# Strassen from step 3 instead of step 5 in a recurrent block with a feed-forward gate, with the weight copies and the sums of weights made earlier

### What is the reference?

```python
xn = layernorm(x)                                  # x: 8 x 8192 x 1024, one sequence a core
Bu = einsum('ph,blh->blp', (B_re + 1j*B_im) * gamma[:, None], xn)
xs = associative_scan(x_t = Lambda * x_(t-1) + Bu_t)     # complex, along the sequence
s  = einsum('hp,blp->blh', C_re + 1j*C_im, xs).real + D * xn
g  = silu(relu(xn @ W1 + b1) @ W2 + b2)            # 1024 -> 4096 -> 1024
out = x + s * g
```

### What was edited?

The products of Strassen begin at step 3 instead of 5. Every weight chunk's bf16 copy is stored in step 0 or 1 (odd places in step 0, even ones in step 1) instead of in steps 0 to 9, so a chunk is cast once or twice and loaded as bf16 after that. The ring has 6 slots from the start; its sixth is taken out for the pieces from the start of step 2 to the first Strassen chunk of step 3. The 12 pieces are loaded and stored by GpSimd's queue, behind its last casting load: 8 in step 2, one after each `state`, and 4 in step 3, after the first four.

```diff
--- before.py
+++ after.py
@@
-K0 = 5
-FIRST_PREP = K0 - 2
+K0 = 3
@@
-FIRST_FAST = NCH * K0
 SLOTS = 6
-RING = 5
+WORK_FROM = INDEX[(K0 - 1, "B", 0)]
+WORK_TO = INDEX[(K0, "V2", 0)]
 
 SLOT, BEFORE = [], []
-_last = {}
+_free, _last = list(range(SLOTS)), {}
 for _n in range(N_ALL):
-    if _n < FIRST_FAST:
-        _s = _n % RING
-    else:
-        _j = (_n - FIRST_FAST) % SLOTS
-        _s = RING if _j == 0 else (FIRST_FAST + _j - 1) % RING
+    if _n == WORK_FROM:
+        _free.remove(SLOTS - 1)
+    if _n == WORK_TO:
+        _free.insert(0, SLOTS - 1)
+    _s = _free.pop(0)
+    _free.append(_s)
     SLOT.append(_s)
     BEFORE.append(_last.get(_s))
     _last[_s] = _n
-
-KEEP_STEP = {}
-for _i, _s in enumerate([6, 7, 7, 8, 8, 9, 9, 6, 8, 7, 5, 9]):
-    KEEP_STEP[ORDER[_i]] = _s
-for _i, _s in enumerate([0, 1, 1, 2, 0, 1, 2, 2]):
-    KEEP_STEP[("W2", _i)] = _s
-for _i, _s in enumerate([2, 2, 3, 3]):
-    KEEP_STEP[("C", _i)] = _s
+WORK_AFTER = max(n for n in range(WORK_FROM) if SLOT[n] == SLOTS - 1)
+
+KEEP_STEP = {c: 1 - i % 2 for i, c in enumerate(ORDER)}
@@
-LOAD_AT = {(FIRST_PREP + p // 6, 3 * (p % 6) + 3): p for p in range(PIECES)}
-STORE_AT = {(FIRST_PREP + p // 6, 3 * (p % 6) + 5): p for p in range(PIECES)}
@@ sync_program, load
-                if n == FIRST_FAST:
+                if n == WORK_TO:
                     eng.wait_ge(d_sums, 32 * PIECES)
@@ sync_program, loop over n
-            if (k, c) in LOAD_AT:
-                load_piece(LOAD_AT[(k, c)])
-            if (k, c) in STORE_AT:
-                store_piece(STORE_AT[(k, c)])
             if not is_cast(n):
                 load(n)
-            if n >= RING - 1 and is_kept(n - RING + 1):
-                keep(n - RING + 1)
+            if n >= SLOTS - 1 and is_kept(n - SLOTS + 1):
+                keep(n - SLOTS + 1)
@@ load_piece and store_piece go from sync_program to gpsimd_program
         def load_piece(p):
             g = p // 4
             if p > 0:
                 eng.wait_ge(d_sums, 32 * p)
+            else:
+                eng.wait_ge(*consumed(WORK_AFTER))
+                if is_kept(WORK_AFTER):
+                    eng.wait_ge(*kept(WORK_AFTER))
...
@@ gpsimd_program, behind its loop of casting loads
+        for p in range(PIECES):
+            load_piece(p)
+            store_piece(p)
@@ vector_program
-            first = 6 * (k - FIRST_PREP)
-            pieces = range(first, first + 6) if FIRST_PREP <= k < K0 else ()
             for m in range(CH):
...
                 state(k, m)
-                if pieces and m in (0, 1, 2, 4, 6):
-                    piece(pieces[(0, 1, 2, 4, 6).index(m)])
+                if k == K0 - 1:
+                    piece(m)
+                if k == K0 and m < PIECES - CH:
+                    piece(CH + m)
...
             ln_stats(k + 1)
-            if pieces:
-                piece(pieces[5])
```

More of the change, by code:

```diff
@@ L169, in build_program @@
     xTf = xT.bitcast(F32)
-    work = ring[RING]
+    work = ring[SLOTS - 1]
     PS = es.enter_context(nc.psum_tensor("PS", [128, 4096], F32))
@@ L326, in load @@
             eng.dma_start(ring[SLOT[n]][:, :], src).then_inc(d_w[SLOT[n]], 16)
[L328 to L347, removed]
         for tb in range(TB):
@@ L393, in gpsimd_program, with load_piece, store_piece @@
     def gpsimd_program(eng):
+        def load_piece(p):
+            g = p // 4
+            if p > 0:
+                eng.wait_ge(d_sums, 32 * p)
+            else:
+                eng.wait_ge(*consumed(WORK_AFTER))
+                if is_kept(WORK_AFTER):
+                    eng.wait_ge(*kept(WORK_AFTER))
+            for c in (("W2", g), ("W2", 4 + g), ("W2", 6 + g), ("W2", 2 + g)) if g < 2 else \
+                    (("C", 0), ("C", 2), ("C", 3), ("C", 1)):
+                eng.wait_ge(*kept(first_kept(c)))
+            eng.dma_start(bass.AP(work, 0, [[4096, 128], [1024, 4], [1, 1024]]),
+                          bass.AP(wb_d.ap().tensor, (12 + 4 * g) * 128 * 4096 + (p % 4) * 1024,
+                                  [[4096, 128], [128 * 4096, 4], [1, 1024]])).then_inc(d_piece, 16)
+        def store_piece(p):
+            g = p // 4
+            eng.wait_ge(v_piece, p + 1)
+            eng.dma_start(bass.AP(wt_d.ap().tensor, 4 * g * 128 * 4096 + (p % 4) * 1024,
+                                  [[4096, 128], [128 * 4096, 3], [1, 1024]]),
+                          bass.AP(work, 1024, [[4096, 128], [1024, 3], [1, 1024]])
+                          ).then_inc(d_sums, 16)
+            eng.dma_start(bass.AP(wt_d.ap().tensor, (4 * g + 3) * 128 * 4096 + (p % 4) * 1024,
+                                  [[4096, 128], [1, 1024]]), tq[:, :]).then_inc(d_sums, 16)
         eng.memset(pq[:, 0:128], 1.0).then_inc(p_id, 1)
@@ L405, in gpsimd_program @@
                     eng.wait_ge(*kept(BEFORE[n]))
-            if n == FIRST_FAST:
-                eng.wait_ge(d_sums, 32 * PIECES)
             eng.dma_start(ring[SLOT[n]][:, :],
```

### What did one profiled run look like?

How to read it: one execution, slowest core, us unless ns; L and a number is a source line. 1 busy time by engine, 2 the same in 40 slices (tenths; PEclk the granted TensorE clock), 3 DMA queues, 4 the chain that set the end, 5 groups by cost and what they waited for, 6 DMA issues and landing times.

```text
span 2747.7 us, 36348 instructions; the slowest of 8 cores (2712.2 to 2747.7 us)
## 1 busy us (share of the span) xinstructions
PE 2619.9 (95%) x12272; PEld 1190.8 (43%) x12272; DVE 2089.5 (76%) x2886; ACT 905.7 (33%) x1260; POOL 71.8 (3%) x140
## 2 busy tenths in 40 slices
PE   7999999997697899999999999999999999999997
PEld 3444444443243344444444444444444444444443
DVE  7967549356664789696977969798896969789695
ACT  4222213131122133434334243433334343343432
POOL 0000000000000000000000000000000000000000
PEclk9988899998899999999999999999999999999999
DMA  9999789997878798998989988867758586776855
GB/s 169 198 171 185 169 149 212 205 179 229 229 151 238 229 184 265 237 249 276 204 302 222 302 276 258 297 225 254 271 210 279 199 299 219 268 254 222 268 182 201
DMA packets 111972, 627.34 MB, mean 228 GB/s; under 512 B 9776, under 2 KB 9776, under 8 KB 46896
## 3 DMA queue, kind: packets, MB, share of 16 engines
q1 hardware_dynamic: 92496, 485.55, 51.3%
q0 software_dynamic: 19296, 139.47, 31.1%
HBM read 692.09 MB, written 71.30 MB: 278 GB/s over the span
## 4 chain that ended last, share of the span: by engine, by line
PE 77%; DMA 13%; DVE 8%; issue 2%; SPq 0%; DVEq 0%; ACT 0%; ACTq 0%; POOLq 0%
PE PS L491 26%; PE PS L542 19%; PE PS L476 13%; PE PS L609 9%; DMA ring<-wb 5%; PE PS L504 4%; PE PS L519 4%; DMA wt<-tq 3%; DMA ring<-w 2%; DMA out<-xt 2%; PE PS L442 1%; DVE yy L1010 1%; DMA wb<-ring 1%; DVE pq L1001 1%; DVE pq L1002 1%
## 5 line engine op out<-in xcount | busy, mean ns | idle before, releaser
L491 PE MATMUL PS<-xT,ring 128*128 128x512 bf16 x4096 | 914.4, 385 | 42.9 <-ACT h L735 30.7
L491 PEld LDWEIGHTS PS<-xT,ring 128*128 128x128 bf16 x4096 | 405.1, 99 | 542.1 <-issue 94.4
L735 ACT ACTIVATE h<-PS,par_s 128x512 bf16<-128x512 f32 x512 | 351.1, 687 | 524.5 <-PE PS L491 524.5
L542 PE MATMUL PS<-ring,h 128*128 128x512 bf16 x2112 | 459.4, 379 | 0.0
L476 PE MATMUL PS<-xT,ring 128*128 128x512 bf16 x2032 | 455.0, 383 | 0.0
L542 PEld LDWEIGHTS PS<-ring,h 128*128 128x128 bf16 x2112 | 206.6, 98 | 249.2
L1010 DVE TENSOR_TENSOR_SCAN yy<-ab,carry,pq 128x512 f32<-128x512 f32 x256 | 314.0, 1268 | 0.0
L476 PEld LDWEIGHTS PS<-xT,ring 128*128 128x128 bf16 x2032 | 200.3, 99 | 244.3 <-issue 19.7
L504 PE MATMUL PS<-ring,h 128*128 128x512 bf16 x1280 | 288.3, 389 | 16.4 <-DMA ring<-wb 15.8
L728 ACT ACTIVATE vx<-PS,ab 128x1024 bf16<-128x1024 f32 x128 | 142.5, 1113 | 409.0 <-PE PS L476 354.0
L504 PEld LDWEIGHTS PS<-ring,h 128*128 128x128 bf16 x1280 | 127.0, 100 | 177.2 <-issue 46.2
(11 more groups left out here) (109 smaller groups left out, 1999.9 us busy)
## 6 DMA issues: line engine op xcount, KB each, us to landing
ring<-wb SPq DMA_DIRECT2D x231, 1024.0 KB, 6.5
ring<-w POOLq DMA_DIRECT2D x132, 1024.0 KB, 17.2
ring<-wt SPq DMA_DIRECT2D x132, 1024.0 KB, 6.3
xt<-x SPq DMA_DIRECT2D x15, 2048.0 KB, 11.3
out<-xt SPq DMA_DIRECT2D x30, 1024.0 KB, 15.1
wb<-ring SPq DMA_DIRECT2D x24, 1024.0 KB, 15.2
wt<-ring SPq DMA_DIRECT2D x12, 768.0 KB, 4.7
wt<-tq SPq DMA_DIRECT2D x12, 256.0 KB, 5.7
```

Of the source, the lines that this page charges most:

```text
L491: inst = eng.matmul(bk(4 + mi % 4), w[:, o:o + 128], xT[:, kc * N:(kc + 1) * N], start=(kc == 0), stop=(kc == CH - 1))
L542: inst = eng.matmul(bk(bank), left(8 * half + jl, q), w[:, jl * 512:(jl + 1) * 512], start=(start and half == 0 and jl == 0), stop=(half = ...
L735: eng.activation(h1[:, mi * N:(mi + 1) * N], bk(4 + mi % 4), AF.Relu, bias=b1[:, mi:mi + 1]).then_inc(a_h1, 1)
```

### How long did it take before?

| | before |
|---|---|
| time, median of 3 | 2745.94 us |
| profiled execution: its own time, span of its slowest core | 2748.77 us, 2747.7 us |
| PE / DVE / ACT busy | 95% / 76% / 33% of the span |
| mean granted TensorE clock, core 4 (the slowest) | 0.972 |
| chain of waits, steps 3 and 4 beside step 2 (start of a step's first B chunk) | 397.25, 568.79, 787.43, 988.56 us |
| one `state` on VectorE, in the chain | 656.67 to 667.03 us |
| step 2: start of B, end of W2 in the chain | 397.25, 535.38 us |
| casting loads (132), copies stored (24) | 17.2 us, 15.2 us from issue to landing (median) |

### What was expected?

The prediction took TensorE to bound the kernel nearly everywhere. From 2746 us it took 100 for Strassen and added 34 and 17 for pieces and 38 for copies: 2735 us, between 2685 and 2790.

### What happened to the run time?

The kernel needs nearly the same time, 0.43% less.

The kernel takes 2734.5 us (median): ratio to before 0.9957, 95% interval 0.9943 to 0.9971. The profiled execution took 2734.63 us, its slowest core (core 1) 2733.6 us.

The account below looks back on a forecast made before the run.

Parts of the forecast that it names:

- Steps 3 and 4 have 100 us to win if Strassen runs there.: The two preparing steps, 218 and 202 us long, become steps of about 160 us with Strassen: about 100 us to win.
- A piece takes 20 us on GpSimd's queue, and eight of them delay C by 34 us.: In step 2 VectorE waits for eight pieces of 20 us; C starts at about 172 us, not 138: 34 us lost.
- The last four pieces cost step 3 17 us.: In step 3 the last four pieces delay the first Strassen chunk and the sums of activations: about 17 us.
- Ten more copies lengthen step 0 by 38 us, 30 for their traffic and 8 because a copy is held up behind the load of the second x tile.: In step 0 ten more copies cost 30 us; with the copy behind the second x load holding up casts, 38 us.
- Step 1 stays.: Step 1 swaps ten casts for cheaper loads and nine copies, and its length stays as it is.

### Why was the prediction right, and where it was not?

The main cause of the small gain: early copies make the kernel 1.5% faster by themselves, and what came with them, eight of the twelve pieces pressed into step 2 and four into half of step 3, gives most or all of that back. With the copies alone moved, the kernel took 2689.9 us (0.985 of the kernel before, which took 2733.5 us beside it); with the whole change it took 2734.5 us (0.9957 of 2746.0). TensorE waits 46.4 us before C in step 2 because VectorE, in program order, waits for a chain of load, sums and store that takes 22 us a round (seven rounds from 440.6 to about 596 us). With that wait alone taken away, at the same traffic and the same VectorE work but without the sums of weights, steps 2 and 3 fall from 214-222 and 190-194 us to 168 and 164-166, and the kernel takes 2648.3 us.

- *Steps 3 and 4 have 100 us to win if Strassen runs there.* The size was right (219 and 201 us, against 157 for a Strassen step), the reason was wrong, and this is the step that failed. The prediction put the loss down to the preparing of the sums and to the missing Strassen products. With copies stored early and no Strassen before step 5, the two steps together already fall by 74 us on the mean of the cores, to 169 to 174 each, with the preparing still in them. They had been long mainly because of the casting loads there: in the kernel before the queue that casts took 86% of the DMA engines' time at the start of step 3, and a 256 KB store landed after 32.6 us, against 9.9 us without casts. Strassen saves some 11 us a step (168 against 157), the six pieces a step cost 3 to 4. The Trainium skill, page DMA: Bandwidth & Descriptors, section Issuing engines are not separate DMA queues, says that transfers issued by Sync and GpSimd interleave on the same 16 engines. This case agrees: the store that took 32.6 us was issued by SyncE, the casts beside it by GpSimd.
- *A piece takes 20 us on GpSimd's queue, and eight of them delay C by 34 us.* The mechanism was right, the term too small: 22 us a round, C 188 us into the step instead of 172, and 49 us lost on the slowest core instead of 34. With six pieces in each of steps 2 and 3, on the same queue, C waits 16.5 us in the two steps together.
- *The last four pieces cost step 3 17 us.* They cost 34: 191 us against 157. VectorE is behind by then, so the first Strassen chunk waits 15.9 us for its load and the sums of activations come 13.7 us late behind it.
- *Ten more copies lengthen step 0 by 38 us, 30 for their traffic and 8 because a copy is held up behind the load of the second x tile.* The sum was right (36 us; 35 on the mean of the cores with the copies alone moved), by full DMA engines (share 1.01 of the step). The hold-up was not: with its wait taken out the copy started at 59 us instead of 86 and landed at 97 instead of 99, and step 0 became at most 5 us shorter, where 12 to 20 had been expected.
- *Step 1 stays.* On the profile's slowest core it fell by 11 us, since TensorE's clock had been at 0.87 there before. On the six cores at full clock it rose, from 168-170 to 174-181 us.
- *No term for what comes after step 4.* 17 us came from there on every core (1589 to 1572 us from the start of step 5 to that of step 15), and equally with the copies alone moved: steps 6 and 7 no longer share the DMA engines with casts and late stores.

On the slowest cores of the two profiles: +36 (step 0), -11, +49, -27, -44 (step 4) and -17 behind make -14 us, of 2747.7 and 2733.6. That the forecast of 2735 us was met to 0.5 us is luck: pieces that cost 32 us more than thought stand against 17 us of late casts, 11 us of step 1, 5 us because a Strassen step takes 157 us and not 160, and 2 us in step 0. The 11 us of step 1 are no work of the change: they are there because in the profiled execution two cores of the kernel before ran that step at a lower clock, and the kernel before took 2733.5 us when it was measured again. That the copies could be a gain in later steps, and not only a cost in step 0, was not weighed at all.

### What carries over to other kernels?

When a stage is long, ask which transfers share its DMA engines before you give its whole loss to the work that is scheduled there: moving the copies alone was worth more than three times the whole change (1.5% against 0.43%). A chain through one buffer costs rounds times the length of a round; count the rounds that fit before the stage's own gate (six of 22 us in 138 us, not eight), and put the rest into the next step. Compare the cores before you read a difference of half a per cent: here two cores at a lower clock in one step of the kernel before were worth as much as the whole gain. Where an engine that works in program order waits for such a chain, test by keeping its traffic and its work and taking only the wait away.

### What did the runs show of the hardware?

- The landing time of a small store depends on what else is in flight: 256 KB took 32.6 us beside nine casting loads in step 3 of the kernel before, and 4.2 us at the end of step 2 of the kernel after. A copy of 1 MB took 37.4 us in step 0 of the kernel after without the wait for the second x tile, where the engines were at a share of 1.01.
- A casting load (1 MB written) landed after 16.3 us in the median of the first two steps before, where 5 copies were stored beside 44 casts, and after 31.2 us in the same steps after, where 23 copies were stored beside 30 casts.
- After the wait of 46.4 us TensorE came back at a lower rate, as its timeline in step 2 of the kernel after shows: the granted clock is 0.56 from 609 to 616 us, close to the lower of its two levels (1.2 and 2.4 GHz), and 1.00 from 616 to 622 us. Over the whole step it is 0.89. The first line below is the first eight matmuls of C behind the wait, the second a line of eight in step 1:

```profile
609.64 3.57 PE L514 MATMUL PS<-ring,xsr 128*128 128x512 bf16 x8 [46.39 <-DVE gg L1038]
```

```profile
391.59 1.89 PE L514 MATMUL PS<-ring,xsr 128*128 128x512 bf16 x8
```
